# A decoder of twelve stages: attention loops written out without barriers, and mixtures that compute their first chunks before the first routing

### Which function is being tuned?

```python
x = x + _L0_attn_ref(_layernorm(x), L0_attn_w_qkv, L0_attn_w_out)
x = x + _L0_xattn_ref(_layernorm(x), ctx_1024, ...)
x = x + _L0_ffn_ref(_layernorm(x), ...)
...
x = x + _L3_attn_ref(_layernorm(x), ...)
x = x + _L3_xattn_ref(_layernorm(x), ctx_1024, ...)
x = x + _L3_ffn_ref(_layernorm(x), ...)

def _L3_ffn_ref(x, Wr, br, W1, b1, W2, b2):
    xt = x.reshape(B * S, D)
    gates = entmax_bisect(xt @ Wr + br)          # 8 experts
    gates = jnp.where(gates > 1e-9, gates, 0.0)
    h = jax.nn.relu(jnp.einsum('td,edf->etf', xt, W1) + b1[:, None, :])
    y = jnp.einsum('etf,efd->etd', h, W2) + b2[:, None, :]
    return jnp.einsum('etd,te->td', y, gates).reshape(B, S, D)
```

### Which lines change?

The loops of the five attentions are gone: all 16 batches are in one block of straight code, without a barrier inside. The barrier behind the opening phases stays in the `pipeline` and `wide_pipeline` stages and goes in the `narrow_pipeline` ones; the last phase of the wide ones joins the block.

In the mixtures `LAG` becomes the number of pieces that the routing is cut in plus 2 (gated: 8 and 10 chunks), 16 (L0) or 28 (L3), and the ring of `hidden` buffers `LAG + 3`. Before the main loop only normalising, transposing and scoring of the first tokens are left; their routing pieces run on VectorE during the first chunks, the transpose of the weights comes at chunk `LAG`. VectorE then scales up to two chunks per step until it has caught up. The routing of later tokens starts `LAG - 1` chunks later than before. The router bias is no longer a matmul per tile but is added by VectorE when it copies the scores, from a bias broadcast in the packed weights.

```diff
 def pipeline(m, emit):
     emit([(None, None, 0), (None, (0, 0), 1)])
     end_stage(m)
-    with m.nc.Fori(0, B // U - 1) as part:
-        emit(phases(part * U))
-        end_stage(m)
-    emit(phases(B - U, left=U))
+    emit([((i % 2, i), ((i + 1) % 2, i + 1) if i + 1 < B else None, i + 2 if i + 2 < B else None) for i in range(B)])
     end_stage(m)
...
 def narrow_pipeline(m, emit):
-    emit(phases(range(-3, U)))
-    end_stage(m)
-    with m.nc.Fori(1, B // U - 1) as part:
-        emit(phases(range(U), part * U))
-        end_stage(m)
-    emit(phases(range(B - U, B + 1)))
+    counts = dict(norm=0, tokens=0, rows=0, quads=0, late=0)
+    emit([Phase(None, i, counts) for i in range(-3, B + 1)])
     end_stage(m)
...
 def wide_pipeline(m, emit):
     emit([(None, None, 0, None), (None, (0, 0), 1, None)])
     end_stage(m)
-    emit(phases(0, opening=True))
-    end_stage(m)
-    with m.nc.Fori(1, B // U - 1) as part:
-        emit(phases(part * U))
-        end_stage(m)
-    emit(phases(B - U, left=U))
-    end_stage(m)
-    emit([(None, None, None, (1, B - 1))])
+    emit([((i % 2, i), ((i + 1) % 2, i + 1) if i + 1 < B else None, i + 2 if i + 2 < B else None,
+           ((i + 1) % 2, i - 1) if i else None) for i in range(B)] + [(None, None, None, (1, B - 1))])
     end_stage(m)
...
-    LAG, RING = 3, 6
+    LAG = routing.pieces + 2 if gated else routing.lead
+    RING = LAG + 3
...
-    WEIGHTS = N + first_of[-1] - 2
+    WEIGHTS = ROUTE + routing.pieces + 1
+    DELAY = LAG - 1
+    def preparing(j):
+        s, at = (1, j - DELAY) if j < M else (j // M + 1, j % M)
+        return (s, at) if s < SUPER and at >= 0 else (None, None)
...
+    def scales(j):
+        def upto(i):
+            return 0 if i < LAG else min(i + 1, 2 * (i - LAG + 1), J)
+        return range(upto(j - 1), upto(j))
...
-                        if router_bias is not None:
-                            nc.tensor.matmul(out, m.ones[0:1, 0:P], router_bias, start=True, stop=False)
-                        last = nc.tensor.matmul(out, xT[:, s % 2, i * P:(i + 1) * P], router, start=router_bias is None,
-                                                stop=True)
+                        last = nc.tensor.matmul(out, xT[:, s % 2, i * P:(i + 1) * P], router, start=True, stop=True)
...
-                for at in range(M):
+                for at in range(WEIGHTS):
                     prepare(0, at)
-                spread(0)
                 for j in range(J + LAG + 4):
                     if j < J:
                         up(j)
-                        if next_use(j) is not None:
-                            spread(next_use(j))
-                        if j // M + 1 < SUPER:
-                            prepare(j // M + 1, j % M)
+                    if j == LAG:
+                        prepare(0, WEIGHTS)
+                    for n in spreads(j):
+                        spread(n)
+                    if j < J:
+                        prepare(*preparing(j))
                     if LAG <= j < J + LAG:
                         down(j - LAG)
...
+        self.pieces = {"softmax of top": 6, "top of softmax": 6, "softmax of top of softmax": 8, "entmax": 11}[kind]
+        self.lead = 28 if kind == "entmax" else 16
```

More of the change, by code:

```diff
@@ L2787, in mixture, with spreads, upto @@
     TURN, LOGITS, ROUTE = (3, 4), 6, 8
-    WEIGHTS = N + first_of[-1] - 2
+    WEIGHTS = ROUTE + routing.pieces + 1
+    DELAY = LAG - 1
+    assert DELAY + WEIGHTS < M and LAG < N
+    def preparing(j):
+        s, at = (1, j - DELAY) if j < M else (j // M + 1, j % M)
+        return (s, at) if s < SUPER and at >= 0 else (None, None)
+    made = [1]
+    for j in range(J):
+        made.append(made[-1] + (next_use(j) is not None))
+    def spreads(j):
+        def upto(i):
+            return 0 if i < LAG else min(made[min(i + 1, J)], made[min(2 * (i - LAG) + 2, J)])
+        return range(upto(j - 1), upto(j))
+    def scales(j):
+        def upto(i):
+            return 0 if i < LAG else min(i + 1, 2 * (i - LAG + 1), J)
+        return range(upto(j - 1), upto(j))
     with ExitStack() as ctx:
@@ L2937, in prepare @@
                         nc.scalar.copy(xT[:, s % 2, k * GN:(k + 1) * GN], bank[:, :]).then_inc(order.free(("xT", s, k)), 1)
-                    if at == LOGITS:
+                    if at == LOGITS and router_bias is None:
                         bank = order.wait(act, ("logits", s))
+                        if s:
+                            act.wait_ge(sem.gate_chosen, s)
                         nc.scalar.copy(logits[:, :, :].rearrange("p t e -> p (t e)"), bank[:, 0:T * ER]
@@ L2976, in result @@
                     nc.scalar.copy(yT[:, :], m.y_banks[g % 2][:, :]).then_inc(sem.y_ready, 1)
-                for at in range(M):
+                for at in range(ROUTE):
                     prepare(0, at)
-                widen(0)
                 for j in range(J + LAG + 1):
@@ L2983, in _ @@
                         activate(j)
[L2984 to L2987, removed]
+                    if j < routing.pieces:
+                        prepare(0, ROUTE + j)
+                    if j == LAG:
+                        prepare(0, WEIGHTS)
+                    for n in spreads(j):
+                        widen(n)
+                    if j < J:
+                        prepare(*preparing(j))
                     if j >= N + LAG and (j - LAG) % N == 0:
@@ L3014, in prepare @@
                         yield
+                    if router_bias is not None:
+                        bank = order.wait(dve, ("logits", s))
+                        nc.vector.tensor_tensor(logits[:, :, :], bank[:, 0:T * ER].rearrange("p (t e) -> p t e", e=ER),
+                                                router_bias.unsqueeze(1).broadcast_to([P, T, ER]), ALU.add
+                                                ).then_inc(order.free(("logits", s)), 1)
                     order.copied(dve, ("logits", s))
@@ L3027, in prepare, with gate_in, scale @@
                     yield
-                def weigh(j):
+                def gate_in(j):
+                    x = chunks[j % N]
+                    dve.wait_ge(sem.gate_ready, j + 1)
+                    if j >= RING:
+                        dve.wait_ge(sem.hidden_used, j - RING + 1)
+                    nc.vector.tensor_tensor(hidden[0:x.rows, j % RING, :], m.up_banks[2 * (j % 2) + 1][0:x.rows, :],
+                                            gate[0:x.rows, j % 3, :], ALU.mult).then_inc(sem.hidden_ready, 1)
+                def scale(j):
                     x = chunks[j % N]
                     own = hidden[0:x.rows, j % RING, :]
[L3032 to L3037, removed]
                     if x.pick is None:
@@ L3050, in add @@
                                             ).then_inc(order.free(("y", g)), 1)
-                for _ in prepare(0):
-                    pass
-                ahead = None
+                ahead = prepare(0)
+                for _ in range(ROUTE):
+                    next(ahead)
                 for j in range(J + LAG + 4):
[L3056 to L3064, removed]
+                    if j < J and gated:
+                        gate_in(j)
+                    for k in scales(j):
+                        scale(k)
+                    if j < routing.pieces:
+                        assert next(ahead, "done") == ("done" if j == routing.pieces - 1 else None)
+                    s, at = preparing(j) if j < J else (None, None)
+                    if at == 0:
+                        ahead = prepare(s)
+                    if s and at < ROUTE + routing.pieces:
+                        assert next(ahead, "done") == ("done" if at == ROUTE + routing.pieces - 1 else None)
                     if j >= N + LAG + 3 and (j - LAG - 3) % N == 0:
@@ L3553, in packed @@
         b1=columns(np.concatenate([w["b1"], w["sb1"]])).reshape(P, 10, 4), b2=np.concatenate([w["b2"], w["sb2"]]),
-        router=w["rW"], router_bias=w["rb"][None], lower=c["c_lower"])
+        router=w["rW"], router_bias=np.broadcast_to(w["rb"], (P, 8)), lower=c["c_lower"])
     qkv = np.zeros((2, P, D), np.float32)
@@ L3589, in packed @@
     p["L3_ffn"] = dict(W1=experts(w["W1"]), W2=halves(w["W2"]), b1=columns(w["b1"]).reshape(P, 8, 4), b2=w["b2"],
-                       router=w["Wr"], router_bias=w["br"][None])
+                       router=w["Wr"], router_bias=np.broadcast_to(w["br"], (P, 8)))
     arrays = {}
```

### What does the profiler show before the change?

One profiled execution on the slowest core, in us unless ns is written; L12 is line 12 of the kernel. 1 busy time (PEld: TensorE's weight loads), 2 busy tenths in 40 slices (PEclk: granted clock), 3 DMA queues, 4 the chain that ended last, 5 costly groups with the idle time before them and its releaser, 6 DMA issues. The chain is left out here.

```text
span 6070.2 us, 74097 instructions
## 1 busy us (share of the span) xinstructions
PE 5381.4 (89%) x28130; PEld 2892.7 (48%) x28130; DVE 3010.9 (50%) x6274; ACT 2216.9 (37%) x3896; POOL 1001.6 (17%) x1428
## 2 busy tenths in 40 slices
PE   6998799997998899999979978888889868997999
PEld 2444444443554455555543345554434337884443
DVE  4664533334665555555535545555755433344443
ACT  2332244442333444444433344441133213332434
POOL 1221100000222233333330024331000000000000
PEclk9998899997998999999989989996689968998999
DMA  2000000000000000000000000000000100000000
GB/s 74 1 0 1 1 0 0 0 0 17 1 0 1 1 1 1 1 1 1 1 16 1 0 34 1 1 1 1 1 1 0 46 0 1 0 1 1 0 0 14
DMA packets 9846, 34.16 MB, mean 6 GB/s; under 512 B 1196, under 2 KB 6828, under 8 KB 8516
## 3 DMA queue, kind: packets, MB, share of 16 engines
q1 hardware_dynamic: 8784, 28.17, 1.2%
q10 hardware_dynamic: 756, 1.80, 0.1%
HBM read 27.87 MB, written 2.10 MB: 5 GB/s over the span
## 5 line engine op out<-in xcount | busy, mean ns | idle before, releaser
L3044 DVE TENSOR_TENSOR hidden<-hidden,weight_wide 128x512 f32<-128x512 f32 (+1 forms) x736 | 508.3, 692 | 713.5 <-ACT hidden L2969 705.1
L2889 PE MATMUL expert_sum<-hidden,L_ffn_weights 128*128 128x512 f32 (+1 forms) x1600 | 857.2, 619 | 0.0
L2969 ACT ACTIVATE hidden<-hidden_up,L_ffn_weights 128x512 f32<-128x512 f32 x576 | 395.9, 687 | 636.5 <-PE hidden_up L2870 636.3
L2870 PE MATMUL hidden_up<-tokens_T,L_ffn_weights 128*128 128x512 f32 x1152 | 601.7, 605 | 0.0
L2889 PEld LDWEIGHTS expert_sum<-hidden,L_ffn_weights 128*128 128x128 f32 (+1 forms) x1600 | 282.4, 192 | 310.7 <-issue 278.2
L2870 PEld LDWEIGHTS hidden_up<-tokens_T,L_ffn_weights 128*128 128x128 f32 x1152 | 222.4, 195 | 275.4 <-issue 247.9
L2092 ACT ACTIVATE probs_T<-scores_T 128x1024 f32<-128x1024 f32 (+1 forms) x256 | 236.0, 922 | 317.5 <-PE scores_T L2080 316.6
L805 ACT ACTIVATE probs_T<-scores_T 128x1536 f32<-128x1536 f32 x128 | 185.7, 1451 | 416.7 <-PE scores_T L787 416.7
L737 DVE TENSOR_REDUCE negmax<-work 128x4 f32<-128x1024 f32 (+1 forms) x192 | 233.5, 1219 | 153.8 <-PE work L728 153.7
L3036 DVE TENSOR_TENSOR hidden<-hidden_up,gate 128x512 f32<-128x512 f32 (+1 forms) x224 | 154.6, 690 | 308.9 <-ACT gate L2964 308.3
L2132 PE MATMUL values<-probs_T,V 128*64 128x256 f32 (+1 forms) x2048 | 252.0, 366 | 50.9 <-ACT attn_out_T L2161 49.2
(11 more groups left out here) (445 smaller groups left out, 9533.5 us busy)
## 6 DMA issues: line engine op xcount, KB each, us to landing
L_ffn_weights<-L_ffn_weights_dram SPq DMA_DIRECT2D x1, 5244.0 KB, 16.9
L_ffn_weights<-L_ffn_weights_dram SPq DMA_DIRECT2D x1, 4184.0 KB, 18.1
L_ffn_weights<-L_ffn_weights_dram SPq DMA_DIRECT2D x1, 3108.0 KB, 13.6
L_ffn_weights<-L_ffn_weights_dram SPq DMA_DIRECT2D x1, 2276.0 KB, 9.3
L_xattn_weights<-L_xattn_weights_dram SPq DMA_DIRECT2D x1, 2124.0 KB, 8.8
L_xattn_weights<-L_xattn_weights_dram SPq DMA_DIRECT2D x1, 2115.0 KB, 7.5
out_dram<-X SPq DMA_DIRECT2D x1, 2048.0 KB, 8.7
L_attn_weights<-L_attn_weights_dram SPq DMA_DIRECT2D x1, 1184.5 KB, 5.3
```

Source lines behind the costliest of these rows:

```text
L2870: nc.tensor.matmul(m.up_banks[j % 4][0:x.rows, :], x.up, mine, start=True, stop=True).then_inc(sem.hidden_full, 1)
L2889: nc.tensor.matmul(m.y_banks[g % 2][:, :], x.down, hidden[0:x.rows, j % RING, :], start=c == 0 and down_bias is None, stop=c == N - 1).the ...
L2969: nc.scalar.activation(hidden[0:x.rows, j % RING, :], m.up_banks[j % 4][0:x.rows, :], x.act, bias=0.0 if x.bias is None else x.bias).then_ ...
L3044: nc.vector.tensor_tensor(own, own, wide[0:x.rows, n % 3, :], ALU.mult).then_inc(sem.scaled, 1)
```

### How fast was the old version?

| what | value |
|---|---|
| median of 3 runs | 6071.38 us |
| profiled execution, its own time | 6071.88 us |
| its span in the trace | 6070.2 us |
| PE busy | 5381.4 us (89%) |
| DVE busy | 3010.9 us (50%) |
| ACT busy | 2216.9 us (37%) |
| POOL busy | 1001.6 us (17%) |
| mean granted TensorE clock | 0.92 |

### What did the forecast say?

TensorE was taken to bound the kernel; 55 us from attentions and 68 us from mixtures made 123 us, less 8 us for waits hidden behind barriers: 6071 - 115 = 5956 us, range 5915 to 6005 us.

### What happened to the run time?

The kernel now needs 3.1% less time.

The changed kernel takes 5878.27 us, the median of 4 runs (5872.05 to 5898.59), beside 6069.83 us for the kernel before in its 4 runs. The ratio is 0.9687, with a 95% interval of 0.9656 to 0.9719: about 190 us less. The forecast was 5956 us (5915 to 6005); 115 us of gain were forecast, some 76 us too few.

The account below looks back on a forecast made before the run.

Parts of the forecast that it names:

- TensorE sets the time.: Whole kernel where the change acts: TensorE is busy 89% of the span, so its idle time and removed matmuls count.
- 17 barriers in the attentions: Five attentions: 44.5 us was not claimed alone; 44.6 us plus about 10 us for the wide attention, together 55 us.
- The router bias: 22 us.: Two mixtures: bias matmuls cost 4.4 us at the start and about 2.2 us per later routing, 22 us in all.
- The first routing hidden behind the first chunks: Four mixture starts: TensorE waits 35.8 us for the first routing, 13.8 us of it in L3_ffn; early chunks fill it.
- An earlier end of the low clock and fewer stalls in the mixtures: Mixtures: earlier steady work ends the start's low clock sooner, and a few second-routing stalls go; some 10 us.
- Slower fetching of straight code and a ring that makes the engines collide: Attentions' 16-batch code and mixtures' longer ring: both gains eaten up, 6110 us; chance 0.02 of slower by over 0.5%.

### Why was the prediction too small?

The main cause of the measured 191 us is time that TensorE no longer stands still, 79 us, and time that it no longer works at half clock, 85 us. The router bias matmuls' own time is another 29 us, and the untouched stages take 2 us back. The forecast had the first and most of the third. The step that failed is its term for the clock: a barrier was priced at TensorE's idle time alone, and the end of low clock and a few stalls in the mixtures together at 10 us.

1. *TensorE sets the time.* Right. The stages that lost 90 and 104 us lost them as idle time of TensorE and as its busy time; VectorE's busy time stayed at 3005 us against 3011.

2. *17 barriers in the attentions: 55 us of idle time go, less 8 us for waits that show up elsewhere.* Right in size: TensorE's idle time fell by 45.6 us. Wrong as the price of a barrier. The same 19640 PE instructions took 44.5 us less. Behind one barrier TensorE stood still for 2.22 us and then worked at a granted clock of 0.50 for 16 us, at its level of 1.2 GHz; 12 of the 17 had a low stretch at or behind them. With only the attentions changed the kernel took 5982.2 us and the attentions were 84 us shorter. With the barriers put back into straight code the attentions were 67 us longer again, after taking off 14 us of half clock in an opening phase that no barrier explains; the kernel's runs say 42 us with 30 us of uncertainty. So by the stage lengths barriers cost most of it, and the loop on the chip 13 us of idle time and up to 11 us of busy time.

3. *The router bias: 22 us.* Too small by 7 us for the matmuls' own time. It counted the bias instructions alone, and the score matmuls between them are slower too: together they are 29 us, from the spacing of the instructions. Wrong as the gain: with the bias as matmuls again the two stages were 24.5 and 22.0 us longer, 46.5 us, with TensorE's idle time unchanged. The other 17 us are clock. It fell to 0.51 for 7 us while the one-row matmuls were going through and TensorE was busy throughout; without them it stayed at 1.00.

4. *The first routing hidden behind the first chunks: 35.8 us of waiting go.* About right. With the first routing put back ahead of the first chunk the four mixtures were 30.9 us longer, 28.9 us of it idle time. L1_ffn gives least, 3.4 us, then L0_ffn with 6.9, L2_ffn with 7.4 and L3_ffn with 13.2 us.

5. *An earlier end of the low clock and fewer stalls in the mixtures: some 10 us.* This is the step that failed in the mixtures. Their busy time fell by 70.0 us, of which 29 us were the bias matmuls and 41 us clock. The place was wrong too: the forecast looked for it at the stages' starts, and the early chunks brought 2 us of busy time. Some 19 us came with moving the bias. The rest came with two things that the forecast passed over: the routing of later tokens begins later and its weights are turned sooner (16 us with a lag of 3 kept, 9 idle and 8 busy), and the long lag itself (another 16 us, 5 idle and 12 busy). In steps, the mixtures went from 2011.8 us to 1971.9 with the bias moved, 1955.5 with the new order, 1939.0 with the long lag and 1908.1 with the early chunks.

6. *Slower fetching of straight code and a ring that makes the engines collide: 6110 us.* Did not happen. Waits at the barriers of the attentions that nothing in the profile ended, one of them 9.6 us, went away with the loops, and the gated chunks' new wait for VectorE is 6.4 us.

In sum, the idle time was forecast at 83 us plus a few stalls and was 79 us. That is close partly by luck, since moving the bias added 9 us of idle time that the forecast lacked, and the new order and the long lag took 14 us away. The bias was forecast at 22 us and was 29 us, and the clock at less than 10 us and was 85 us. That one term is the miss. It could have been read in the trace before: the window behind one barrier has 0.50 in its clock column.

### What carries over to other kernels?

Price a stall of TensorE at its idle time and then read the granted clock of the next 10 to 20 us: in these attentions the second part was as large as the first (44.5 and 45.6 us), though not every barrier had it. A barrier inside a stage is worth straight code if the program can be written out. When very small matmuls sit between large ones, see whether the clock falls while they run, and whether another engine can do their work in a copy that it makes anyway.

### What did the runs show of the hardware that was not expected?

- The clock fell although TensorE was busy in every microsecond of the 5 us before: 7 us at 0.51 behind some 3 us of alternating one-row and 128-row matmuls with 8 columns. A wait for VectorE some microseconds earlier is there in the changed kernel too. The same scoring without the one-row matmuls, 1.85 us long, left it at 1.00.
- The length of a stall didn't settle whether the clock fell. Of three barriers in L1_attn with 1.78 us of idle time each, one was followed by 17 us at 0.51 and two by 17 us at 1.00. In the kernel before, 1.70 us behind a barrier of L0_attn was followed by half clock and 1.83 us behind one of L3_xattn was not.
- The low clock can outlast the stall by far. In L0_attn's opening, with the same instructions, four of eight profiled executions stayed at half clock for some 21 us, the kernel before and the changed one among them, two for some 35 us, from 15 us earlier on, and two for 51 us. Of the long ones, this is the one with the bias matmuls back; TensorE is busy in all of the last 36 us:

```profile
72.20:87.40 15.20, 12.29 (x34) 5.46 (x36) 5.22 (x9) 2.95 (x4) 1.28 (x2) 0.50 0.00 1
87.40:123.40 36.00, 36.00 (x134) 15.46 (x132) 12.90 (x21) 7.06 (x13) 4.74 (x8) 0.50 0.00 1
```

  The changed kernel was back at 1.00 from 92 us on:

```profile
71.40:92.00 20.60, 17.12 (x55) 7.30 (x56) 7.03 (x11) 3.12 (x4) 1.28 (x2) 0.50 0.00 1
92.00:123.40 31.40, 31.37 (x211) 15.05 (x208) 19.19 (x27) 13.10 (x24) 8.57 (x12) 1.00 0.00 1
```

  Why the one comes back sooner was not found. The 51 us make L0_attn 14 us longer, and that is a part of the spread between runs of one kernel.
